# The first phase's loop over token groups written out, with constant wait values

## The diff under test

The loop on each engine and its two-group body are replaced by Python's own loop over groups 1 to 30. Each group's stages are then emitted as instructions of their own, with the group's number as a constant in every wait value and DMA address. The order of stages, the operations, the tiles and the semaphores are the same. `steps_of` no longer takes the engine to loop on, nor `ahead`.

```diff
-def steps_of(eng, engine, groups, body, ahead=0):
+def steps_of(engine, groups, body):
 
     body(Step(-1, -1, 1, FRONT, engine, groups))
     body(Step(0, 0, 0, FIRST, engine, groups))
-    pairs = (groups - 2 - ahead) // 2
-    with eng.Fori(0, pairs) as i:
-        body(Step(2 * i + 1, i, 1, WHOLE, engine, groups))
-        body(Step(2 * i + 2, i + 1, 0, WHOLE, engine, groups))
-    for n in range(2 * pairs + 1, groups - 1):
+    for n in range(1, groups - 1):
         body(Step(n, n // 2, n % 2, WHOLE, engine, groups))
     body(Step(groups - 1, (groups - 1) // 2, 1, LAST, engine, groups))
     body(Step(groups, groups // 2, 0, TAIL, engine, groups))
...
-        steps_of(sp, "SP", GROUPS, body, ahead=2)
+        steps_of("SP", GROUPS, body)
...
-        steps_of(pe, "PE", GROUPS, body)
+        steps_of("PE", GROUPS, body)
...
-        steps_of(act, "ACT", GROUPS, body)
+        steps_of("ACT", GROUPS, body)
...
-        steps_of(dve, "DVE", GROUPS, body)
+        steps_of("DVE", GROUPS, body)
...
-        steps_of(pool, "POOL", GROUPS, body)
+        steps_of("POOL", GROUPS, body)
```

## What the kernel has to compute

```python
x = L0_attn_x                                     # (4, 2048, 512) float32
xn = _layernorm(x)
s = _L0_attn_ref(xn, ...)      # gated linear recurrence, 16 heads of 32
g = _silu(_L0_ffn_ref(xn, ...))  # 8 experts, hidden 2048, capacity 1024 each
return x + s * g

# inside _L0_attn_ref
mixed = silu(causal_conv4(x @ W_qkv.T)); q, k, v = split(mixed)
z = x @ W_z.T; beta = sigmoid(x @ W_b.T)
g = -exp(A_log) * softplus(x @ W_a.T + dt_bias)
q = l2norm(q) * HD ** -0.5; k = l2norm(k)
def step(S, inp):
    S = S * exp(g_t) + outer(k_t, v_t * b_t)
    return S, q_t @ S
out = rmsnorm(scan(step)) * silu(z) @ W_out.T

# inside _L0_ffn_ref
routes = argmax(softmax(xf @ W_sw + b_sw)); pos = running count within its expert
h = gelu(buf @ W1 + b1); expert_out = h @ W2 + b2   # rows over capacity keep xs
```

## The kernel as it stood

| | before |
|---|---|
| time, median of 3 runs | 3169.02 us (3166.54 to 3169.45) |
| profiled execution: time | 3168.69 us |
| profiled execution: span in the trace | 3166.9 us |
| granted TensorE clock, mean | 0.968 |
| TensorE matmuls, busy | 2942.0 us (93%) |
| VectorE, busy | 2248.1 us (71%) |
| ScalarE, busy | 1793.0 us (57%) |
| GpSimd, busy | 948.6 us (30%) |
| instructions in the trace | 80257 |
| q8 instruction | 239 packets, 3.92 MB |
| q14 instruction | 99 packets, 0.81 MB |

### Profiler output for the unedited kernel

How to read it: one execution, slowest core, us unless ns; L and a number is a source line. 1 busy time by engine, 2 the same in 40 slices (tenths; PEclk the granted TensorE clock), 3 DMA queues, 4 the chain that set the end, 5 groups by cost and what they waited for, 6 DMA issues and landing times. The chain is left out here.

```text
span 3166.9 us, 80257 instructions
## 1 busy us (share of the span) xinstructions
PE 2942.0 (93%) x29109; PEld 2555.2 (81%) x29109; DVE 2248.1 (71%) x4690; ACT 1793.0 (57%) x3256; POOL 948.6 (30%) x1239
## 2 busy tenths in 40 slices
PE   6999889998989889998996999999999999999997
PEld 5888888888878788887885888888888888888886
DVE  5888888988888888988893455555555556555555
ACT  4666666666666656666662455555555455555553
POOL 3333333333333333333332222221222222221212
PEclk9999999999999999999997999999999999999999
DMA  3222223222232222322225233433433223534421
GB/s 102 66 80 74 84 60 86 69 76 70 76 81 67 81 66 81 80 78 70 76 72 183 88 120 119 160 121 125 136 103 133 70 99 109 166 116 138 134 78 62
DMA packets 219714, 305.22 MB, mean 96 GB/s; under 512 B 53391, under 2 KB 103183, under 8 KB 219376
## 3 DMA queue, kind: packets, MB, share of 16 engines
q1 hardware_dynamic: 191728, 243.69, 24.8%
q0 software_dynamic: 27648, 56.81, 5.9%
HBM read 225.70 MB, written 68.26 MB: 93 GB/s over the span
## 5 line engine op out<-in xcount | busy, mean ns | idle before, releaser
L478 PE MATMUL bank_pj<-xT_hi,wT_hi 128*128 128x256 f32 x2048 | 617.7, 302 | 0.5 <-ACT kv L693 0.5
L479 PE MATMUL bank_pj<-xT_lo,wT_hi 128*128 128x256 f32 x2048 | 598.3, 292 | 0.9 <-issue 0.9
L480 PE MATMUL bank_pj<-xT_hi,wT_lo 128*128 128x256 f32 x2048 | 596.8, 291 | 0.0
L1395 DVE TENSOR_TENSOR hid_lo<-hid,hid_hi 128x512 fp32r<-128x512 f32 x256 | 177.3, 693 | 427.3 <-ACT hid_hi L1353 427.3
L478 PEld LDWEIGHTS bank_pj<-xT_hi,wT_hi 128*128 128x128 f32 x2048 | 413.7, 202 | 11.7 <-issue 6.3
L479 PEld LDWEIGHTS bank_pj<-xT_lo,wT_hi 128*128 128x128 f32 x2048 | 413.1, 202 | 1.1 <-issue 0.9
L480 PEld LDWEIGHTS bank_pj<-xT_hi,wT_lo 128*128 128x128 f32 x2048 | 411.8, 201 | 0.0
L1390 DVE TENSOR_TENSOR w_lo<-w_raw,w_hi 128x512 fp32r<-128x512 f32 x256 | 177.0, 692 | 168.9 <-ACT w_hi L1326 168.9
L925 DVE SCALAR_TENSOR_TENSOR kv<-pre,cw,kv 128x256 f32<-128x256 f32 x512 | 279.6, 587 | 6.8
L1326 ACT CAST w_hi<-w_raw 128x512 fp32r<-128x512 f32 x256 | 159.6, 623 | 216.7 <-PE bank_sc L1290 216.7
L1351 ACT ACTIVATE hid<-bank_o,b_e 128x512 f32<-128x512 f32 x128 | 88.3, 690 | 237.4 <-PE bank_o L1277 237.4
(11 more groups left out here) (246 smaller groups left out, 7834.6 us busy)
## 6 DMA issues: line engine op xcount, KB each, us to landing
w_raw<-in_W SPq DMA_DIRECT2D x64, 1024.0 KB, 7.1
xg<-in_x SPq DMA_DIRECT2D x32, 512.0 KB, 4.6
xs_tab<-xs SPq DMA_DIRECT2D x32, 512.0 KB, 4.5
qbd<-qc SPq DMA_DIRECT2D x256, 64.0 KB, 2.0
EB<-e_tab SPq DMA_DIRECT2D x256, 64.0 KB, 2.2
cumbc<-cum_tab SPq DMA_DIRECT2D x128, 128.0 KB, 3.0
vbd<-v_tm SPq DMA_DIRECT2D x256, 64.0 KB, 2.4
s_tab<-s_sb SPq DMA_DIRECT2D x64, 256.0 KB, 2.6
```

The costliest lines, as they stand in the source:

```text
L478: pe.matmul(dst, ah, bh, start=i == 0, stop=False)
L479: pe.matmul(dst, ah, bl, start=False, stop=False)
L480: mm = pe.matmul(dst, al, bh, start=False, stop=i == len(pairs) - 1)
L1395: dve.tensor_tensor(hid_lo[f % 2][:, :], hid[f % 2][:, :], hid_hi[f % 2][:, :].bitcast(F32), ALU.subtract).then_inc(hid_lo_ready, 1)
```

## Forecast, written ahead of the run

TensorE was taken to bound the first phase; 15 edges of 6.3 us give 95 us, less about 9 us that may return, so 86 to 95 us go: 3079 us, range 3050 to 3108.

## Measured

Faster: a run takes 2.3% less time than it did.

| | before | after |
|---|---|---|
| time, median | 3169.23 us (4 runs, 3166.54 to 3171.77) | 3097.82 us (4 runs, 3093.71 to 3099.41) |
| ratio to before, 95% interval | | 0.9773 (0.9756 to 0.979) |
| span of the profiled execution | 3166.9 us | 3097.3 us |
| granted TensorE clock, mean | 0.968 | 0.981 |
| first DMA of the second phase is issued at | 1710.13 us | 1610.12 us |

The kernel became faster by 71.4 us, 2.3%. But the two phases moved in opposite directions: the first became 100 us shorter, and the second, whose source was not touched, 30 us longer. The last three table lines come from the timeline of SyncE's queue in the profiled execution, whose span fell by 69.6 us. The times of an expert are the distances between its loads of `b_row`, one per expert.

What follows compares the result with a forecast made beforehand.

Steps and rivals of the forecast that it cites:

- TensorE bounds the first phase, and the price of an edge is its standstill: First phase: TensorE busy 90.36 of 100 us; each loop edge costs 6.3 us, its standstill plus slow matmuls behind.
- 15 edges of 6.3 us are 95 us; some of it comes back, 0 to 9 us: First phase: removing all edges saves 95 us; about 9 return if groups settle at 49.2 us, leaving 86 to 95.
- Register arithmetic goes too; I give it nothing: First-phase loop: register arithmetic ahead of the waits disappears with the loop, with no gain counted for it.
- Straight code is fetched without a gap; the bodies have none: Written-out first phase: instructions are fetched as within a loop body, without a gap, so no standstill is added.
- The large form of the danger: First phase: written-out code fetched worse, 4.6 us standstill in each of 30 groups, +43 us, 3212 us; chance of slower 0.04.
- Nothing in the second phase changes: Second phase, the expert loop: its time stays as before, so no cost or gain was counted there.

## Review

### Why the prediction was close, and which of its steps were wrong

The prediction gave 3079 us (3050 to 3108); 3097.82 us was measured. It went by one mechanism, loop edges removed from the first phase, and forecast 86 to 95 us from it; 100 us went there. The mechanism was right, the closeness of its sum was luck, as told below, and a cost in the second phase was missed.

**Main cause of the measured outcome.** In the kernel before, at each of the 14 jumps back in the first phase's loop (its edges), TensorE stood still for about 4.6 us and VectorE for about 2.6 us, both with nothing in the profile to wait for, and the granted TensorE clock was 0.50 behind it. VectorE's row between 150 and 1540 us of the kernel before:

```profile
DVE osum L802 <- issue: 33.2, 13, 3.3
```

Writing the loop out removed both: the first phase ends at 1610 us instead of 1710 us. With TensorE and VectorE alone written out, the first phase gained 95 of these 100 us. The change gives 30 us back in the second phase, because TensorE's unchanged expert loop landed at another place in its program. That leaves 70 us in the profiled executions and 71.4 us by the medians.

**"TensorE bounds the first phase, and the price of an edge is its standstill."** The ownership was wrong. With TensorE's program alone written out, the first phase gained 33 us, and the kernel as a whole took 0.999 of its old time. TensorE then waited 34.8 us, 14 times, for the normalised input `xn`, which comes through VectorE's first stages of the next pass, behind VectorE's own jump. With the four other engines written out and TensorE left in its loop, the gain was 14 us. The two standstills lie side by side: the end of the step is the later of two chains, and taking one away exposes the other. The distance between GpSimd's scatters, one in each group, from which the edge was priced, held both. The timeline had shown it: around the edge in which TensorE idles 4.55 us, VectorE idles 2.21 us ahead of `osum`, with "issue" as the releaser. The hundred microseconds read as undisturbed, 650 to 750, held an edge as well (TensorE idle for 4.41 us ahead of 741.76), so TensorE's 90.36 and VectorE's 85.94 us of busy time were not those of free running.

**"15 edges of 6.3 us are 95 us; some of it comes back, 0 to 9 us."** Both terms were off, in opposite directions. The loop of 15 passes jumps back 14 times, and the edge that was read was the second dearest: over all scatters of the kernel before, the intervals with an edge have a mean of 54.1 us and those between them 48.6, so an edge cost 5.5 us and 14 of them 78 us. Nothing came back. On the contrary, the groups of the kernel after have a mean of 47.8 us, 0.8 us less than those without an edge before, which over 30 intervals is about 25 us more. The two make the 102 us by which the 30 intervals shrank. That 78 and 25 add up to nearly the predicted 95 is luck. What shortened the groups away from the edges was not separated by a run.

**"Register arithmetic goes too; I give it nothing."** The larger part of this holds, the nothing is not shown. With a body of six groups, in which every wait still compares with a computed value, 4 of 14 jumps are left and the first phase gained 66 us of the 100. The four jumps account for some 22 of the other 34 us. The remaining 12 may be register arithmetic; no run separates it.

**"Straight code is fetched without a gap; the bodies have none."** The large form of the danger, 4.6 us in each of 30 groups, did not come. But gaps there are, before and after. In the looped kernel TensorE stood still once in each of the 15 passes, some 31 us behind the edge, 25.3 us in all; the one looked at lies between a weight load and its own matmul. In the written-out kernel it stood still within a run of 128 small matmuls: 17.1 us in 15 times between 150 and 1540 us, at most 2.2 us. The gaps in straight code were there on both sides of the change, so the forecast hardly suffered from them.

**"Nothing in the second phase changes."** This is the step that made the kernel slower than forecast. The second phase became 30 us longer; the first, 5 to 14 us better than forecast, hid part of it. The expert loop on TensorE is 1717 instructions, 6.7 blocks of 256. Before, it started at place 13 within a block and touched 7 blocks; the written-out code ahead of it moved it to place 128, where it touches 8. There, 53 instruction packets came in 1140 us instead of 12, and each jump cost some 3.3 us of standstill and 2.5 us more in matmuls at half the clock: 184 us an expert instead of 177.8. With the change kept and TensorE's program shifted by 141 instructions, back to place 13, the experts took 177.8 us each and 9 packets were fetched. With the old loops kept and the program shifted by 115, to place 128, they took 184 us and 53 packets.

The Trainium skill, "Runtime: NRT & Kernel Launch", section "Instruction fetch mechanics", says that a taken branch whose target is outside the current two-page window stalls for a fetch, and gives TensorE a memory of 2048 instructions, which is eight blocks. Three bodies bear on it. The one of 2907 instructions stalled at every edge, which agrees with both. The one of 1717 touching seven blocks did not stall (0.23 us from matmul to matmul), although its start lies more than two blocks back; that speaks against two pages on TensorE, and for the larger memory. The same 1717 touching eight blocks did stall, although that is within 2048 instructions. A block fetched ahead of the branch, past the end of the loop, would explain the eighth, but no run here shows the order in which blocks are replaced.

### What to carry to other kernels

When an "issue" gap stands at a loop's edge on one engine, look at the same instant on every other engine: gaps side by side must be removed together (33 us with TensorE's loop gone, 14 us with the four others', 100 us with all). The distance between two marks on any engine prices them as a whole, if it is averaged over all edges and the jumps are counted: one edge read 6.3 us, the 14 together 5.5. Before the code ahead of a tight loop is lengthened or shortened, count that later loop's instructions and where it starts within a block of 256. Here a shift that changed no source line of a TensorE body of 1717 instructions cost 6 us a pass. Instruction packets in the loop's window show at once which of the two cases one has: 9 to 12 in 1140 us, or 53.

### What the runs showed of the hardware

- A jump on TensorE can be free (0.23 us from matmul to matmul across it) or cost a standstill of about 3 us, with identical instructions, by the place of its body alone (1717 instructions, place 13 or 128 within 256).
- At place 185 the same body cost 187.5 us a pass, at place 128 184, at place 13 177.8; at 185 there are about two standstills a pass where 128 has one, and why is open.
- VectorE's jump showed 2.6 to 2.7 us of standstill in the first phase (33.2 us in 13 before, 34.9 in 13 with TensorE written out). ScalarE's, with TensorE and VectorE written out, hardly held TensorE up: it waited 2.7 us in all for `xn`.
- Straight code on TensorE has standstills too: 1.79 us after 121 of 128 small matmuls in the written-out kernel, 2.25 us between a weight load and its own matmul in the looped one, both with "issue" as the releaser.
- A semaphore increment by itself on TensorE took 0.16 us (with 115 of them ahead the first transposes start at 18.58 us, with 141 at 22.57).
- The kernel before differed by 0.4% between two chips (3171.26 and 3183.84 us), more than one of the effects looked for; every ratio here is against its own chip.
